# The first attention of an eight-step network: masks on GpSimd, one exp a head, the division on VectorE

## The chip, the cores and the metric

The kernel runs on one core of a Trainium2 chip. The metric is the device time of one launch in microseconds (us). TensorE multiplies matrices, ScalarE (ACT) applies functions, VectorE (DVE) does elementwise work and reductions, GpSimd (POOL) does elementwise work too, and SyncE (SP) issues the loads. Each engine works through its own list of instructions in order; semaphores tie the lists together.

## The reference, cut to what matters

The program is four layers of attention and feed-forward on x of 2 x 1024 x 256. The change touches the first attention alone: 16 heads of 64, 77 keys, a factor for every score and a mask.

```python
q = (queries @ Wq + bq)...; k = (keys @ Wk + bk)...; v = (values @ Wv + bv)...
att = jnp.einsum('bhqd,bhkd->bhqk', q, k) / jnp.sqrt(jnp.float32(D_K))
att = att * attention_weights            # (2, 16, 1024, 77)
att = jnp.where(attention_mask, -jnp.inf, att)
att = jax.nn.softmax(att, axis=-1)
out = jnp.einsum('bhqk,bhkd->bhqd', att, v)
...
return out @ Wo + bo
x = x + _L0_xattn_ref(_layernorm(x), ctx_1024, ctx_1024, fside, mask, ...)
```

## The kernel before

The weights are folded first: A (256 x 1232 per batch) turns a normalised input straight into all 16 heads' scores, and VO turns the 1232 probabilities of a row straight into the layer's output. Then 16 tiles of 128 rows go through the main loop. A tile's scores are 128 x 1232 (16 heads of 77) and come in three banks of PSUM: heads 0 to 5, 6 to 11, 12 to 15 (462, 462 and 308 columns; the list BANKS).

Each engine has a function body(t, u) that handles one step of several tiles at once, each at its own lag; `pipeline` writes the first six bodies out, puts the middle ones in a loop of two bodies a turn, and writes the last six out. In a written-out body indices and semaphore values are constants, in the loop they are computed by the engine's queue. The order of the work is the order of the statements.

- TensorE (pe_main): scores of bank 0; the transposition of the probabilities of an earlier tile (turn, L636) in three groups; the transposition of the next normalised input (turn_lnx, L605); the product with VO (L654); scores of banks 1 and 2 in between. The scores of a bank may overwrite PSUM when VectorE has taken it (sc_freed). A tile's scores start when the low part of its input is made (lnT_lo_taken).
- VectorE (dve_main): for tile t-3 each bank of scores times the factors (L715), after the third bank the mask for the whole tile (L723: mask times -1e30 plus scores) and the maxima of the 16 heads (L726); the low part of the transposed input (L737); for tile t-4 the sum of the exps (L742) and the reciprocal (L746); the residual add (L753) with statistics (L242); the normalisation (L763); the statistics of a next input (L769 to L774).
- GpSimd (pool_main): subtracts the maxima (L858, "shifted"), multiplies the exps by the reciprocals (L853, "probs_done"), and takes the root for the normalisation (L866).
- ScalarE (act_main): copies of transposed probabilities (L792, L794) and of the transposed input (L826), and one exp over the whole tile (L832).
- SP loads the factors for two tiles and the masks for four tiles at a time into two buffers each (sp_side_late, L382 and L388); a buffer is loaded anew when VectorE has counted the tiles that used it (sc_steps).

The other two attentions of this kind (the second and fourth layers) use the same functions with fside False. Between layers all engines meet in a barrier.

```python
                            eng.wait_ge(s["sc_freed"], 3 * (T0 + T) + 3)
                            ...
                                eng.scalar_tensor_tensor(out=v, in0=of_tile(mk, T, 0, H, CT), scalar=L.mask_value, in1=v,
                                                         op0=ALU.mult, op1=ALU.add).then_inc(s["sc_steps"], 1)
                                eng.wait_ge(s["sc_steps"], SC0 + NSC * T + 1)
                            eng.tensor_reduce(mx[:, i, :], v, AX, ALU.max).then_inc(s["sc_steps"], 1)
```

Of the kernel before, what the change touches and what calls it, by code (L numbers as in the profile page):

```python
# [24 lines left out]
P = 128  # L25
# [10 lines left out]
CT = 4  # L36
# [8 lines left out]
class Attention:  # L45


    def __init__(self, name, dims, biased, fside, mask_value, split_out):
# [3 lines left out]
        self.scale = float(self.hd) ** -0.5  # L52
# [5 lines left out]
def pipeline(eng, n, lead, step, body):  # L58

    for t in range(lead):  # L60
        body(t, t % step)
    with eng.Fori(0, (n - lead) // step) as i:
        for u in range(step):
            body(i * step + (lead + u), (lead + u) % step)
    for t in range(n, n + lead):
        body(t, t % step)
# [23 lines left out]
def build(nc, d, only=range(8)):  # L90
    ctx = ExitStack()
    with ctx:
# [218 lines left out]
        attention_tiles = {"tiles": 0, "means": 0, "sc_steps": 0, "split": 0}  # L311

        def attention(L):
# [51 lines left out]
            if L.mask_value is not None:  # L365
                s["side_loaded"] = sem(n + "side_loaded")
                if L.fside:
                    s["masks_loaded"] = sem(n + "masks_loaded")
                else:
                    s["mask_added"] = sem(n + "mask_added")  # L370
# [5 lines left out]
            T0, SC0 = attention_tiles["tiles"], attention_tiles["sc_steps"]  # L376
# [191 lines left out]
            NSC = 2 if L.fside else 1  # L568
# [105 lines left out]
            def dve_main(eng):  # L674
                eng.wait_ge(x_loaded, 16 * B)

                def body(t, u):
                    def low(k):
# [15 lines left out]
                        ins.then_inc(s["pT_lo_taken"], 1)  # L694
                    def of_scores(g):
# [23 lines left out]
                        if g == 2:  # L719
                            eng.wait_ge(s["sc_freed"], 3 * (T0 + T) + 3)  # L720
                            if L.fside:
                                eng.wait_ge(s["masks_loaded"], 16 * (T // CT + 1))
                                eng.scalar_tensor_tensor(out=v, in0=of_tile(mk, T, 0, H, CT), scalar=L.mask_value, in1=v,  # L723
                                                         op0=ALU.mult, op1=ALU.add).then_inc(s["sc_steps"], 1)
                                eng.wait_ge(s["sc_steps"], SC0 + NSC * T + 1)
                            eng.tensor_reduce(mx[:, i, :], v, AX, ALU.max).then_inc(s["sc_steps"], 1)  # L726

                    of_scores(0)
                    low(0)
                    low(1)  # L730
                    of_scores(1)
                    if live(t, 2, NT):
# [6 lines left out]
                    if live(t, 4, NT):  # L739
                        T, i = t - 4, u  # L740
                        eng.wait_ge(s["exp_done"], T0 + T + 1)
                        eng.tensor_reduce(sm[:, i, :], pr[i][:, 0:HK].rearrange("p (h k) -> p h k", k=S2), AX, ALU.add).then_inc(s["sum_steps"], 1)  # L742
                        eng.wait_ge(s["sum_steps"], 2 * (T0 + T) + 1)
                        if has_before(T, 2):
                            eng.wait_ge(s["probs_done"], T0 + T - 1)
                        eng.reciprocal(rs[:, i, :], sm[:, i, :]).then_inc(s["sum_steps"], 1)  # L746
                    low(2)
                    of_scores(2)
                    if live(t, 6, NT):
# [7 lines left out]
                    if L.fside and live(t, 1, NT):  # L757
# [7 lines left out]
                    if live(t, 0, NT):  # L765
# [8 lines left out]
                        eng.tensor_scalar(ve[:, i:i + 1], mv[:, i, 1:2], EPS, None, ALU.add).then_inc(s["ln_stats"], 1)  # L774
                if not L.fside and L.mask_value:
# [5 lines left out]
            def act_main(eng):  # L781
                def body(t, u):
# [13 lines left out]
                    def take_scores(g):  # L796
# [8 lines left out]
                        eng.activation(sc[i][:, h0 * S2:h1 * S2], psum[:, o:o + (h1 - h0) * S2], ACT.Copy).then_inc(s["sc_freed"], 1)  # L805
                    if not L.fside and live(t, 0, NT):
# [20 lines left out]
                    if live(t, 2, NT):  # L827
# [1657 lines left out]
```

## Time and profile before

| what | us |
|---|---|
| three runs | 1701.19, 1701.61, 1701.94 (median 1701.61) |
| profiled execution, its own time | 1704.35 |
| its span, first to last instruction | 1702.6 |
| main loop of the first attention, within the span | about 53 to 255 |
| there: VectorE busy | 163.2 |
| there: TensorE busy | 163.6 |
| there: GpSimd busy | 81.1 |
| there: ScalarE busy | 49.2 |

Times in the trace are counted from the start of the span. Overlapped instructions of one engine count once as busy, and the end of a matmul is modelled.

### The profile page before, as it was taken

What the parts mean: (1) busy time and instruction counts of PE and PEld (TensorE: products, weight loads), DVE (VectorE), ACT (ScalarE), POOL (GpSimd) and SP (SyncE); (2) the same over time, 40 slices, a digit from 0 to 9 for tenths busy, and PEclk for the clock granted to TensorE, in tenths of its full rate; (3) what the DMA queues carried; (4) which work ended last, traced back from release to release, by engine and by line L of the source; (5) the groups of instructions that cost most, each with busy time, mean ns of one, the idle gap of its engine ahead of it and who ended that gap; (6) DMA issues with size and microseconds to landing.
All of it is one profiled execution on the core that took longest, in us unless ns stands there. A gap on an engine that the chain in (4) does not pass through costs nothing.

```text
span 1702.6 us, 23578 instructions
## 1 busy us (share of the span) xinstructions
PE 1456.1 (86%) x7932; PEld 1107.4 (65%) x7932; DVE 1106.5 (65%) x2316; ACT 781.7 (46%) x1236; POOL 388.9 (23%) x288
## 2 busy tenths in 40 slices
PE   6788886999997799878789899899898995899555
PEld 5667665888887699866335555555555873789523
DVE  4588868656766477632665766656655556789786
ACT  1222224222221455521886887787783102444284
POOL 1244434422222265510010000000000000465302
PEclk9899997999998899989899999999999998899876
DMA  7421202000000200040000000000000001000001
GB/s 243 149 63 41 74 0 99 1 1 0 0 0 1 73 1 0 0 179 1 1 1 1 1 1 1 1 1 1 1 1 1 1 8 47 1 0 0 0 1 49
DMA packets 33381, 44.48 MB, mean 26 GB/s; under 512 B 11779, under 2 KB 29317, under 8 KB 30742
## 3 DMA queue, kind: packets, MB, share of 16 engines
q1 hardware_dynamic: 33302, 43.44, 7.7%
q8 instruction: 47, 0.77, 0.2%
q14 instruction: 32, 0.26, 0.1%
HBM read 41.34 MB, written 2.10 MB: 26 GB/s over the span
## 4 chain that ended last, share of the span: by engine, by line
PE 41%; issue 23%; DVE 20%; ACT 8%; POOL 6%; DVEq 1%; POOLq 1%; DMA 0%; ACTq 0%; SPq 0%
PE psum L275 7%; PE psum L276 6%; PE psum L277 6%; PE psum L1665 4%; PE psum L1714 4%; POOL f_h_lo L1224 3%; PE psum L1644 3%; DVE a_sm L742 2%; DVE a_sc L723 2%; PE psum L492 2%; PE psum L636 2%; ACT a_ring L1755 2%; ACT a_pr L832 1%; PE psum L484 1%; POOL a_sc L858 1%
## 5 line engine op out<-in xcount | busy, mean ns | idle before, releaser
L1762 ACT ACTIVATE a_ring<-a_fT,a_txt 128x512 f32<-128x512 f32 x306 | 194.3, 713 | 2.8 <-PE psum L1665 2.8
L1945 DVE TENSOR_SCALAR a_ring<-a_fT,a_txt 128x512 f32<-128x512 f32 x310 | 128.8, 482 | 86.0 <-PE psum L1665 85.5
L1755 ACT ACTIVATE a_ring<-a_ring 128x2048 f32<-128x2048 f32 (+1 forms) x80 | 146.8, 1854 | 32.9 <-DVE a_ring L1945 32.6
L1665 PE MATMUL psum<-a_ring,a_wide 128*32 128x512 f32 x1232 | 153.6, 602 | 8.5 <-ACT a_ring L1755 6.4
L853 POOL TENSOR_TENSOR a_pr<-a_pr,a_rs 128x1232 f32<-128x1232 f32 x48 | 108.0, 2250 | 166.7 <-DVE a_rs L746 166.7
L792 ACT ACTIVATE a_pT<-psum 128x512 fp32r<-128x512 f32 (+1 forms) x144 | 65.7, 490 | 171.8 <-PE psum L636 171.5
L1811 POOL TENSOR_TENSOR rstd<-ve,mhalf 128x4 f32<-128x4 f32 x12 | 13.0, 1084 | 554.0 <-DVE ve L1900 554.0
L858 POOL TENSOR_TENSOR a_sc<-a_sc,a_mx 128x1232 f32<-128x1232 f32 x48 | 108.3, 2256 | 62.4 <-DVE a_mx L726 56.0
L275 PE MATMUL psum<-a_A,a_lnT 128*128 (+2 forms) x288 | 116.9, 406 | 6.0 <-DVE a_lnT_lo L737 4.6
L1714 PE MATMUL psum<-f_wd,m_h 128*128 128x256 f32 x512 | 121.1, 379 | 0.3 <-DVE x L2025 0.2
L1714 PEld LDWEIGHTS psum<-f_wd,m_h 128*128 128x128 f32 x512 | 96.8, 189 | 16.4 <-issue 0.6
L276 PE MATMUL psum<-a_A_lo,a_lnT 128*128 (+2 forms) x288 | 104.5, 363 | 0.0
L277 PE MATMUL psum<-a_A,a_lnT_lo 128*128 (+2 forms) x288 | 104.0, 361 | 0.0
L1224 POOL TENSOR_TENSOR f_h_lo<-f_h,f_h_hi 128x512 fp32r<-128x512 f32 x48 | 63.7, 1327 | 173.5 <-ACT f_h_hi L1192 173.5
L275 PE MATMUL psum<-a_VO,a_pT 128*128 (+1 forms) x320 | 95.3, 298 | 7.5 <-DVE a_pT_lo L690 5.8
L275 PE MATMUL psum<-m_lnT,f_wg_hi 128*128 128x512 f32 x192 | 91.0, 474 | 6.7 <-DVE m_lnT_lo L1914 4.2
L1203 ACT ACTIVATE f_th<-psum 128x512 f32<-128x512 f32 x48 | 28.7, 598 | 144.4 <-PE psum L277 144.4
L1665 PEld LDWEIGHTS psum<-a_ring,a_wide 128*32 128x32 f32 x1232 | 33.7, 110 | 92.9 <-issue 62.2
L276 PE MATMUL psum<-a_VO_lo,a_pT 128*128 (+1 forms) x320 | 90.0, 281 | 0.0
L277 PE MATMUL psum<-a_VO,a_pT_lo 128*128 (+1 forms) x320 | 89.9, 281 | 0.0
L636 PE MATMUL psum<-ident,a_pr 128*128 128x128 f32 x480 | 71.9, 282 | 18.2 <-POOL a_pr L853 18.2
L742 DVE TENSOR_REDUCE a_sm<-a_pr 128x16 f32<-128x1232 f32 x48 | 68.8, 1434 | 26.1 <-ACT a_pr L832 25.8
(320 smaller groups left out, 3682.6 us busy)
## 6 DMA issues: line engine op xcount, KB each, us to landing
a_fs<-in_fside SPq DMA_DIRECT2D x8, 1232.0 KB, 6.5
a_mk<-in_mask SPq DMA_DIRECT2D x4, 616.0 KB, 9.1
a_wk<-in_a_Wk SPq DMA_DIRECT2D x2, 1024.0 KB, 4.9
a_wv<-in_a_Wv SPq DMA_DIRECT2D x2, 1024.0 KB, 7.0
a_wqT<-in_a_WqT SPq DMA_DIRECT2D x2, 1024.0 KB, 9.1
a_wo<-in_a_Wo SPq DMA_DIRECT2D x2, 1024.0 KB, 10.7
x<-in_x SPq DMA_DIRECT2D x2, 1024.0 KB, 13.7
f_wg<-in_f_wg SPq DMA_DIRECT2D x1, 2048.0 KB, 7.5
```

The source lines that it names most:

```text
L275: eng.matmul(out, w_hi, v_hi, start=start, stop=False, skip_group_check=True)
L276: eng.matmul(out, w_hi, v_lo, start=False, stop=False, skip_group_check=True)
L277: return eng.matmul(out, w_lo, v_hi, start=False, stop=stop, skip_group_check=True)
L636: ins = eng.transpose(psum[0:rows, o:o + P], pr[i][:, P * r:P * r + rows], ident[:])
L853: eng.tensor_tensor(v, v, rs[:, i, :].unsqueeze(2).broadcast_to([P, H, S2]), ALU.mult).then_inc(s["probs_done"], 1)
L858: eng.tensor_tensor(v, v, mx[:, i, :].unsqueeze(2).broadcast_to([P, H, S2]), ALU.subtract).then_inc(s["shifted"], 1)
L1224: eng.tensor_tensor(h_lo[m % 4][:], h[m % 2][:], h_hi[m % 4][:].bitcast(F32), ALU.subtract).then_inc(lo_done, 1)
L1665: ins = eng.matmul(bank(RHO)[32 * q:32 * q + 32], wide[:, e, 31 - r:63 - r], ring[i % RING][:, q, :], start=k == 0, stop=r == last and e = ...
L1714: ins = eng.matmul(bank(O0 + q // 2, D * (q % 2), D), h[j % 4][:, P * q:P * q + P], d3[:, k, :], start=k % 2 == 0 and q % 2 == 0, stop=k % ...
L1755: eng.activation(to[:, 0:len(ts), :], to[:, 0:len(ts), :], ACT.Tanh).then_inc(tanh_done, 1)
L1762: ins = eng.activation(to[:, q, :], fT[c % 2][:, e, :], ACT.Tanh, bias=txt[:, e, col:col + 1])
L1945: ins = eng.tensor_scalar(ring[i % RING][:, q, :], fT[c % 2][:, e, :], txt[:, e, col:col + 1], None, ALU.add)
```

## The change

For the first attention (fside True), and for it alone:

- GpSimd makes, for each tile, a float mask of +1e30 or 0 from the loaded bytes (mf, two buffers) and does the root; it no longer shifts or multiplies. Its 22 bodies are all written out.
- The scale of the scores is negated, so that scores come with the opposite sign and the mask is added.
- VectorE adds the mask bank by bank, and takes each bank's minima right after.
- ScalarE does one exp for each head, exp(minimum - score), with the minimum as bias; for heads 0 to 5 it also gives the sum (accum_out).
- VectorE sums the other ten heads (6 to 15), takes the reciprocals and multiplies the probabilities itself.
- The order of VectorE's body is another: the sum, the first bank, the division, then mask and minima of each bank in turn.
- sc_steps counts six steps a tile in place of two.

The other attentions' statements are put into functions and keep their order.

```diff
-        self.scale = float(self.hd) ** -0.5
+        self.scale = float(self.hd) ** -0.5 * (-1.0 if fside else 1.0)
...
+            if L.fside:
+                mf = [M(n + f"mf{i}", [P, HK]) for i in range(2)]
...
-            NSC = 2 if L.fside else 1
+            NSC = 6 if L.fside else 1
+            SUMMED = BANKS[1][1]
...
+                    def sum_of_exps():
...
+                        h0 = SUMMED if L.fside else 0
+                        eng.wait_ge(s["exp_done"], T0 + T + 1)
+                        eng.tensor_reduce(sm[:, i, h0:H], pr[i][:, h0 * S2:HK].rearrange("p (h k) -> p h k", k=S2), AX, ALU.add).then_inc(s["sum_steps"], 1)
...
-                            if L.fside:
-                                eng.wait_ge(s["masks_loaded"], 16 * (T // CT + 1))
-                                eng.scalar_tensor_tensor(out=v, in0=of_tile(mk, T, 0, H, CT), scalar=L.mask_value, in1=v,
-                                                         op0=ALU.mult, op1=ALU.add).then_inc(s["sc_steps"], 1)
...
+                    def mask(g):
...
+                        if g == 0:
+                            eng.wait_ge(s["mask_made"], T + 1)
+                        eng.wait_ge(s["sc_freed"], 3 * (T0 + T) + g + 1)
+                        eng.tensor_tensor(sc[i][:, part], sc[i][:, part], mf[i][:, part], ALU.add).then_inc(s["sc_steps"], 1)
+                        eng.wait_ge(s["sc_steps"], SC0 + NSC * T + 2 * g + 1)
+                        eng.tensor_reduce(mx[:, i, h0:h1], sc[i][:, part].rearrange("p (h k) -> p h k", k=S2), AX, ALU.min).then_inc(s["sc_steps"], 1)
...
+                    def divide():
...
+                        eng.wait_ge(s["sum_steps"], 2 * (T0 + T) + 2)
+                        eng.tensor_tensor(v, v, rs[:, i, :].unsqueeze(2).broadcast_to([P, H, S2]), ALU.mult).then_inc(s["probs_done"], 1)
...
+                    if L.fside:
+                        sum_of_exps()
+                        of_scores(0)
+                        divide()
+                        mask(0)
+                        of_scores(1)
+                        mask(1)
+                        lower_input()
+                        of_scores(2)
+                        mask(2)
+                        add_output()
+                        normalise_input()
+                        input_statistics()
...
+                    def exps(g):
...
+                        eng.wait_ge(s["sc_steps"], SC0 + NSC * T + 2 * g + 2)
+                        for k in range(h0, h1):
+                            at = slice(k * S2, (k + 1) * S2)
+                            if k < SUMMED:
+                                ins = eng.activation(pr[i][:, at], sc[i][:, at], ACT.Exp, bias=mx[:, i, k:k + 1], scale=-1.0, accum_out=sm[:, i, k:k + 1])
+                            else:
+                                ins = eng.activation(pr[i][:, at], sc[i][:, at], ACT.Exp, bias=mx[:, i, k:k + 1], scale=-1.0)
...
                     take_pT(2)
                     take_scores(2)
+                    for g in range(3):
+                        exps(g)
...
+                    if L.fside and live(t, 2, NT):
+                        T, i = t - 2, u
+                        eng.wait_ge(s["masks_loaded"], 16 * (T // CT + 1))
+                        if has_before(T, 2):
+                            eng.wait_ge(s["sc_steps"], SC0 + NSC * (T - 1))
+                        eng.tensor_scalar(mf[i][:].rearrange("p (h k) -> p h k", k=S2), of_tile(mk, T, 0, H, CT), -L.mask_value, 1.0, ALU.mult, ALU.mult).then_inc(s["mask_made"], 1)
-                pipeline(eng, NT, 6, 2, body)
+                pipeline(eng, NT, NT if L.fside else 6, 2, body)
```

## Rows read from the trace of the kernel before

**Rows 1.** Busy time by engine, steady stretch: us, busy (instructions) each, then granted clock.

```profile
93.00:210.00 117.00, 95.71 (x480) 80.91 (x479) 102.44 (x146) 29.58 (x58) 49.89 (x30) 0.94 0.25 65
```

**Rows 2.** Timeline of VectorE: start, us, engine, line; maxima of tiles 0, 3, 12, 15.

```profile
61.26 0.64 DVE L715 TENSOR_TENSOR a_sc<-psum,a_fs 128x462 f32<-128x462 f32 x1 [1.26 <-PE psum L277]
...
64.32 1.44 DVE L726 TENSOR_REDUCE a_mx<-a_sc 128x16 f32<-128x1232 f32 x1
...
96.03 1.44 DVE L726 TENSOR_REDUCE a_mx<-a_sc 128x16 f32<-128x1232 f32 x1
...
204.23 1.44 DVE L726 TENSOR_REDUCE a_mx<-a_sc 128x16 f32<-128x1232 f32 x1
...
237.71 1.44 DVE L726 TENSOR_REDUCE a_mx<-a_sc 128x16 f32<-128x1232 f32 x1
```

**Rows 3.** Timeline of VectorE, one tile in the loop.

```profile
100.97 1.19 DVE L715 TENSOR_TENSOR a_sc<-psum,a_fs 128x462 f32<-128x462 f32 x2 [0.29 <-issue]
102.08 0.41 DVE L737 TENSOR_TENSOR a_lnT_lo<-psum,a_lnT 128x256 fp32r<-128x256 f32 x1
102.41 1.43 DVE L742 TENSOR_REDUCE a_sm<-a_pr 128x16 f32<-128x1232 f32 x1
...
104.07 0.48 DVE L715 TENSOR_TENSOR a_sc<-psum,a_fs 128x308 f32<-128x308 f32 x1
105.05 2.70 DVE L723 SCALAR_TENSOR_TENSOR a_sc<-a_mk,a_sc 128x1232 f32<-128x1232 f32 x1 [0.49 <-DVE a_sc L715]
107.78 1.44 DVE L726 TENSOR_REDUCE a_mx<-a_sc 128x16 f32<-128x1232 f32 x1
109.13 0.41 DVE L753 TENSOR_TENSOR x<-x,psum 128x256 f32 x1
...
110.03 1.66 DVE L763 TENSOR_SCALAR a_lnx<-x,mv,rstd 128x255 f32 x1
111.61 0.41 DVE L769 BATCH_NORM_STATS2 tile_stats<-x 128x6 f32 x1
...
112.28 0.15 DVE L774 TENSOR_SCALAR ve<-mv 128x1 f32<-128x1 f32 x1
113.28 1.19 DVE L715 TENSOR_TENSOR a_sc<-psum,a_fs 128x462 f32<-128x462 f32 x2 [0.85 <-issue]
```

**Rows 4.** Two lines' instructions: duration in ns min/median/max, first and last start.

```profile
L723 DVE SCALAR_TENSOR_TENSOR a_sc<-a_mk,a_sc x16: 1444/2692/3259, 62.8 to 234.4; 128x1232 f32<-128x1232 f32 x10, 128x1232 f32<-128x1232 uint8 x6
...
L763 DVE TENSOR_SCALAR a_lnx<-x,mv,rstd x16: 405/1662/1768, 54.9 to 218.0; 128x255 f32 x10, 128x255 f32<-128x255 f32 x6
```

**Rows 5.** Timeline of GpSimd beside the tile of rows 3.

```profile
104.20 2.25 POOL L853 TENSOR_TENSOR a_pr<-a_pr,a_rs 128x1232 f32<-128x1232 f32 x1 [2.79 <-DVE a_rs L746]
109.29 2.25 POOL L858 TENSOR_TENSOR a_sc<-a_sc,a_mx 128x1232 f32<-128x1232 f32 x1 [2.85 <-DVE a_mx L726]
112.51 0.55 POOL L866 TENSOR_TENSOR rstd<-ve,mhalf 128x1 f32<-128x1 f32 x1 [0.97 <-DVE ve L774]
```

**Rows 6.** Groups by line and shape, whole span: count, busy us, mean ns, idle before.

```profile
L2335 DVE TENSOR_TENSOR x<-x,f_ot 128x1024 f32<-128x1024 f32 x4 | 4.9, 1225 | 0.1
...
L1971 DVE TENSOR_REDUCE a_g<-a_prod 128x4 f32<-128x320 f32 x8 | 3.4, 465 | 0.0
...
L832 ACT ACTIVATE a_pr<-a_sc 128x1232 f32<-128x1232 f32 x48 | 59.0, 1229 | 8.9 <-POOL a_sc L858 8.9
...
L1772 ACT ACTIVATE a_g<-a_g,a_bc 128x4 f32<-128x4 f32 x8 | 1.9, 288 | 6.3 <-DVE a_g L1974 6.3
```

**Rows 7.** One line's instructions: GpSimd's mask of the fourth layer's attention.

```profile
L846 POOL TENSOR_SCALAR a_ma<-a_mk x1: 1224/1224/1224, 1444.6 to 1444.6; 128x1232 f32<-128x1232 uint8 x1
```

**Rows 8.** Timeline of ScalarE, two short activations with a bias.

```profile
925.51 0.47 ACT L1772 ACTIVATE a_g<-a_g,a_bc 128x4 f32<-128x4 f32 x2
```

**Rows 9.** Timeline of TensorE, the last tile's first transposition.

```profile
246.87 1.09 PE L636 MATMUL psum<-ident,a_pr 128*128 128x128 f32 x8 [2.47 <-POOL a_pr L853]
```

**Rows 10.** DMA issues of the page: size each, us to landing.

```profile
a_fs<-in_fside SPq DMA_DIRECT2D x8, 1232.0 KB, 6.5
```

More of the change, by code:

```diff
@@ L61, in pipeline @@
         body(t, t % step)
[L62 to L65, printed above, removed]
+    if n > lead:
+        with eng.Fori(0, (n - lead) // step) as i:
+            for u in range(step):
+                body(i * step + (lead + u), (lead + u) % step)
+    for t in range(n, n + min(lead, 6)):
         body(t, t % step)
@@ L728, in body @@
[L728 to L732, printed above, removed]
+                            eng.tensor_reduce(mx[:, i, :], v, AX, ALU.max).then_inc(s["sc_steps"], 1)
+                    def mask(g):
+                        if not live(t, 3, NT):
+                            return
+                        T, i = t - 3, 1 - u
+                        o, h0, h1 = BANKS[g]
+                        part = slice(h0 * S2, h1 * S2)
+                        if g == 0:
[4 more added lines that the diff above has]
+                        eng.tensor_reduce(mx[:, i, h0:h1], sc[i][:, part].rearrange("p (h k) -> p h k", k=S2), AX, ALU.min).then_inc(s["sc_steps"], 1)
@@ L738, in body, with add_output @@
                                           lnT[i][:].rearrange("p a n -> p (a n)").bitcast(F32), ALU.subtract).then_inc(s["lnT_lo_taken"], 1)
[L739 to L749, printed above, removed]
+                    def add_output():
+                        if not live(t, 6, NT):
+                            return
                         T, i = t - 6, u
@@ L756, in body, with normalise_input @@
                             statistics(eng, T)
-                    if L.fside and live(t, 1, NT):
+                    def normalise_input():
+                        if not live(t, 1, NT):
+                            return
                         T, i = t - 1, 1 - u
@@ L774, in body @@
                         eng.tensor_scalar(ve[:, i:i + 1], mv[:, i, 1:2], EPS, None, ALU.add).then_inc(s["ln_stats"], 1)
+                    if L.fside:
[12 more added lines that the diff above has]
+                    else:
+                        of_scores(0)
+                        low(0)
+                        low(1)
+                        of_scores(1)
+                        lower_input()
+                        sum_of_exps()
+                        low(2)
+                        of_scores(2)
+                        add_output()
+                        input_statistics()
                 if not L.fside and L.mask_value:
@@ L826, in body @@
                         eng.activation(lnT[i][:].rearrange("p a n -> p (a n)"), bank(7, 0, KT * P), ACT.Copy).then_inc(s["lnT_taken"], 1)
-                    if live(t, 2, NT):
+                    if not L.fside and live(t, 2, NT):
                         T, i = t - 2, u
-                        eng.wait_ge(s["shifted"], T0 + T + 1)
+                        eng.wait_ge(s["shifted"], SH0 + T + 1)
                         if has_before(T, 2):
@@ L848, in body @@
                 def body(t, u):
-                    if live(t, 4, NT):
+                    if not L.fside and live(t, 4, NT):
                         T, i = t - 4, u
@@ L853, in body @@
                         eng.tensor_tensor(v, v, rs[:, i, :].unsqueeze(2).broadcast_to([P, H, S2]), ALU.mult).then_inc(s["probs_done"], 1)
-                    if live(t, 3, NT):
+                    if not L.fside and live(t, 3, NT):
                         T, i = t - 3, 1 - u
```

37 lines of the change are left out of this document (32 added, 5 removed).

## The prediction

> **What bounds the kernel now.** Only the first attention changes, so I first cut the time into stages and ask which engine sets the pace there. In its steady stretch VectorE is busy 102.4 of 117 us, TensorE 95.7, GpSimd 49.9, ScalarE 29.6 [rows 1]. The ends of VectorE's row maxima mark the tiles: tile 0 at 64.32 + 1.44 = 65.76, tile 3 at 97.47, tile 12 at 205.67, tile 15 at 239.15 [rows 2]. So nine tiles between 3 and 12 take 108.2 us, 12.02 each; per tile TensorE needs 95.7/9.73 = 9.8 and ScalarE 3.0.
>
> One tile of VectorE's own order [rows 3] shows the same: hardly a gap, except 0.49 before the mask step (L723) and 0.85 or 0.29 at a body's end. So VectorE's instructions are the cycle. Two of them are far longer than their work. The mask step takes 2.70 here and 1.44 at its shortest; the normalisation (L763) 1.66 against 0.41 [rows 4]. Beside each stands a GpSimd instruction: L853 runs 104.20 to 106.45 under the mask step, which ends 1.30 later; L858 runs 109.29 to 111.54 under the normalisation, which ends 0.15 later [rows 5]. VectorE stood still until GpSimd was through.
>
> **The change part by part, per tile of a steady body.** Removed: GpSimd's shift and its multiplication (2.25 each), the 2.70 mask step, one whole-tile maximum, the whole-tile sum, the single exp. Added, with their prices:
>
> A reduction costs 1.43 us for 1232 columns [rows 3] and 0.465 for 320 [rows 6], 1.06 ns a column: 0.94 for the 770 columns of the ten heads that are still summed, 0.61 for 462, 0.45 for 308. An operation on two SBUF tensors costs 1.225 for 1024 columns [rows 6]; at the same slope 1.44 for 1232, 0.63 for 462, 0.47 for 308. An instruction that waits for the one before starts 0.03 after its end (L723 to L726), one that does not starts 0.09 before its end (L726 to L753) [rows 3].
>
> In VectorE's new order: sum 0.97 and reciprocal 0.20 (0.23 with the wait between them, as L742 to L715 shows), first bank times factors 0.55, division 1.35: 3.07. Mask and minimum of bank 0: 0.66 + 0.52 = 1.18, to 4.25. Bank 1: 0.67 + 1.18, to 6.10. Low part of the input (L737) 0.33, to 6.43. Bank 2: 0.51 + 0.50 + 0.36 = 1.37, to 7.80. Output add with its statistics 0.90 (L753 to L763), normalisation without GpSimd beside it 0.33, next input's statistics 0.82 (L769 to the end of L774): 9.85. The gap at the end of a body, 0.85 or 0.29, mean 0.57: 10.42. The 0.49 gap goes with the mask's addresses, which move to GpSimd, whose bodies are written out; address work for the factors now stands behind the short reciprocal, and some of the new waits may show. I take 0.15 for these, an estimate between nothing and the old 0.49, nearer to the low end because new waits stand behind instructions of half a microsecond. **Cycle 10.6 us**, from 10.4 to 10.9.
>
> What must stay hidden under it:
>
> ScalarE. A biased activation of 4 columns lasts 0.288 [rows 6], two in a row 0.47 [rows 8], so 0.18 from start to start; a column costs (1.229 - 0.288)/1228 = 0.00077 [rows 6]. One of 77 columns makes 0.24 to 0.25, and 16 make 4.0. The trace has no accumulator output. Its cost a lies between nothing and a whole short biased instruction, 0.288; I take 0.1. So S = 16e + 6a is 4.0 to 5.7, I take 4.6. Exps of bank 0 may start at 4.4 in the body; even all of S behind that ends at 10.1, before the next body's sum. ScalarE had 9 us free per tile. The transposed copies queued behind the exps are needed by TensorE only after the next input's transposition; TensorE's 9.8 us hold them.
>
> GpSimd. Its mask for a tile follows the root (L866) of the same body and must be there at 3.2 in VectorE's next body. The nearest row has the same operation, kinds and size, 1.22 (L846) [rows 7], but reads one flat run, the new one 16 rows of 77 bytes; bounds 1.22 and a two-input instruction's 2.25 [rows 5]. I take 1.22. From the start of VectorE's ve (L774) 0.23 + 0.55 + 0.03 + 1.22 = 2.03 to its end [rows 5]; the division starts 0.15 + 0.57 + 0.15 + 1.72 = 2.6 after the same point. No overlap.
>
> The Trainium skill speaks against the change here: its page "SBUF — State Buffer", section "SBUF: two separate sides", calls the pair of SBUF ports that VectorE and GpSimd share an exclusive lock, which an instruction of VectorE with two SBUF inputs also takes. The 2.70 and 1.66 above agree [rows 3, 4]. The change gives VectorE four such instructions a tile in place of one; by that rule the sum stands while none of the four meets GpSimd's mask, and where one does it becomes that of the first rival.
>
> TensorE. Scores of a tile start when the low input is made (6.4 in the body); all its work of a body is 9.8 and the next such point comes 10.6 later. Slack 0.8, at the mean clock 0.94 of this stretch (1.0 is 2.4 GHz) [rows 1].
>
> DMA. Two tiles' factors land in 6.5 us [rows 10]; two tiles now take 21 us. The buffers are freed by the same per-tile count as before. In the code SP's queue issues nothing else there, and the masks, now needed by GpSimd some 4 us earlier than by VectorE, are asked for two bodies ahead; nothing to pay.
>
> Negating the scale costs nothing: L430 multiplies by a number anyway. The other two attentions keep their order.
>
> **The sum.** Tile 0: bank 1 is multiplied at 61.26, waiting for TensorE [rows 2]; from there 0.67 + 1.18 + 0.33 + 1.37 + 0.09 = 3.64, so 64.9, not 65.76. Filling bodies have no loop gap and at first no output add: 9.85 - 0.90 = 8.95; with a short wait for the exps 9.1, where (97.47 - 65.76)/3 = 10.6 were [rows 2]. Tile 3's has the add and the first loop addresses: 10.25. Tile 3 then ends at 64.9 + 9.1 + 9.1 + 10.25 = 93.35 (before 97.47, gain 4.1). Nine times 10.6: tile 12 at 188.75 (205.67, gain 16.9). Draining: to tile 13 7.80 + 0.90 + 0.33 + 0.82 + 0.85 = 10.7; to tile 14 9.05; to tile 15 8.4 (no low input): 216.9 (239.15, gain 22.3).
>
> After the last maximum the old kernel needed 7.72 us until TensorE's transposition at 246.87 [rows 9]: shift, exp, sum, reciprocal, multiplication. Now: four exps 1.1, sum 0.97, reciprocal 0.28, division 1.44 and 0.05 to hand over: 3.84. Gain 3.9. All that follows waits for this in order and shifts. Total gain 26.1. The profiled span of 1702.6 becomes 1676.5; the median 1701.61, which lies 1.0 below that span (the profiled execution itself is 1704.35), becomes 1675.5. **I forecast 1676 us.** With cycles of 10.4 to 10.9, and the filling up to 0.7 a tile worse because TensorE's 9.8 don't fit into 9.1, it goes from 1673 to 1680.
>
> **Rivals.**
>
> *GpSimd's mask meets the division.* If the 16 short rows cost 2.25, the mask ends 3.06 after ve; in the loop the division would stand 0.5 longer, in the filling bodies, without loop gap, 1.1: 9 x 0.5 + 3 x 1.1 = 8, so 1684. For it: rows 4, VectorE does stand still. Against: the count of elements is that of L846, with one input.
>
> *ScalarE becomes the bound, and the kernel slower.* The next sum waits for the exps and the mask of bank 0 follows the sum, so the cycle is at least 4.4 + S + 0.1. The sixteen intervals break even at (173.4 + 0.85 + 3.9)/15 = 11.87 us a tile, where 173.4 is old tile 0 to 15 [rows 2]; that is S = 7.4. If exps don't overlap at all, e = 0.288 + 73 x 0.00077 = 0.344, and an accumulator costs as much as an exp, S = 22 x 0.346 = 7.6, the cycle 12.1, and 15 x 0.24 = 3.6 us are lost: 1705. For it: no accumulator in the trace. Against: two short biased activations took 0.47, not 0.58 [rows 8].
>
> *TensorE becomes the bound.* At a clock of 0.85, not 0.94, its 9.8 become 10.8 and, with the hand-over, cycles near 11.2: 12 x 0.6 = 7, so 1683. For it: the slack is 0.8 where it was 2.2. Against: the mean of 0.94 was measured with that larger idle time, and nothing in the row says that less of it costs clock.
>
> *The change does little*: would need both VectorE savings, stall and length, to be absent; the stall is gone with L853 and L858, so only through a rival above.
>
> **Numbers.** Forecast 0.62; mask meets division 0.15; TensorE 0.08; ScalarE 0.15, of which 0.03 still faster, 0.04 within 0.2% (3.4 us, about what the measurement tells from no change) and 0.08 slower. Faster 0.62 + 0.15 + 0.08 + 0.03 = 0.88, same 0.04, slower 0.08. The range takes the forecast's own 1673 to 1680, four more below (no stray waits, gaps of 0.29 throughout: 9 x 0.4), and the first and third rivals with room above them: 1669 to 1692.
>
> **What would show it.** Right: row minima of one bank 10.6 us apart in the loop; normalisation back at 0.41; division near 1.44 with GpSimd idle; a GpSimd mask near 1.22 ending before it; ScalarE near 8 us per tile and idle before the sum. Wrong: a division or mask step over 2 us; VectorE idle before the sum, released by an exp; VectorE idle before a bank's product, released by TensorE; gaps over 0.2 between mask and minimum, which would mean that queue work, not elements, sets the pace.

## The result, and the profile after

The changed kernel takes 1678.63 us (median of 4 runs, 1676.12 to 1679.39) where the kernel before, run beside it, took 1701.78: a ratio of 0.9856 with a 95% interval of 0.9836 to 0.9876. That is 1.4% faster, 2.6 us from the forecast of 1676. The profiled execution has a time of its own of 1679.39 and a span of 1677.6, 25.0 less than before.

Groups by line and shape, VectorE, the whole first attention (50 to 240 us): count, busy us, mean ns, idle before.

```profile
L760 DVE TENSOR_TENSOR a_pr<-a_pr,a_rs 128x1232 f32<-128x1232 f32 x16 | 23.1, 1442 | 0.0
L750 DVE TENSOR_TENSOR a_sc<-a_sc,a_mf 128x462 f32<-128x462 f32 x32 | 21.4, 669 | 0.7
...
L706 DVE TENSOR_REDUCE a_sm<-a_pr 128x10 f32<-128x770 f32 x16 | 15.2, 951 | 4.2 <-ACT a_pr L877 2.5 <-issue 1.4
L750 DVE TENSOR_TENSOR a_sc<-a_sc,a_mf 128x308 f32<-128x308 f32 x16 | 7.7, 479 | 0.5
...
L791 DVE TENSOR_SCALAR a_lnx<-x,mv,rstd 128x255 f32 x10 | 4.0, 398 | 0.0
```

Against [rows 4] the two stalls are gone: the mask is three adds of 0.67, 0.67 and 0.48 in place of 2.69, the normalisation 0.40 in place of 1.66. The division is the 1.44 forecast.

Timeline of VectorE: the last bank's minima of tiles 0, 3, 12 and 15, the marks that answer to [rows 2]; then GpSimd's mask and VectorE's division in two tiles of the loop, one for each of its two bodies, answering to [rows 5].

```profile
63.99 0.47 DVE L752 TENSOR_REDUCE a_mx<-a_sc 128x4 f32<-128x308 f32 x1
...
93.14 0.47 DVE L752 TENSOR_REDUCE a_mx<-a_sc 128x4 f32<-128x308 f32 x1
...
187.45 0.47 DVE L752 TENSOR_REDUCE a_mx<-a_sc 128x4 f32<-128x308 f32 x1
...
216.62 0.47 DVE L752 TENSOR_REDUCE a_mx<-a_sc 128x4 f32<-128x308 f32 x1
```

```profile
106.80 1.22 POOL L949 TENSOR_SCALAR a_mf<-a_mk 128x1232 f32<-128x1232 uint8 x1
...
117.52 1.22 POOL L949 TENSOR_SCALAR a_mf<-a_mk 128x1232 f32<-128x1232 uint8 x1
```

```profile
108.56 1.43 DVE L760 TENSOR_TENSOR a_pr<-a_pr,a_rs 128x1232 f32<-128x1232 f32 x1
109.91 0.63 DVE L750 TENSOR_TENSOR a_sc<-a_sc,a_mf 128x462 f32<-128x462 f32 x1
110.58 0.63 DVE L752 TENSOR_REDUCE a_mx<-a_sc 128x6 f32<-128x462 f32 x1
...
118.82 1.43 DVE L760 TENSOR_TENSOR a_pr<-a_pr,a_rs 128x1232 f32<-128x1232 f32 x1
```

The marks end at 64.46, 93.61, 187.92 and 217.09. Nine tiles of the loop take 94.31 us, 10.48 each (12.02 before). The mask is done at 108.02, 0.54 before the division; in the loop's other body, at 118.74, only 0.08 before it.

Busy time by engine in the steady stretch, as in [rows 1].

```profile
93.00:190.00 97.00, 85.87 (x468) 74.15 (x467) 88.42 (x190) 61.32 (x253) 15.93 (x19) 1.00 0.31 79
```

VectorE is busy 88.4 of 97, and TensorE's granted clock is 1.00, its upper level of 2.4 GHz, where the mean was 0.94.

Stage by stage, where the span's 25.0 us went (before, after, from the marks, [rows 2] and [rows 9]):

| stage | before | after | gain | forecast gain |
|---|---|---|---|---|
| to tile 0's mark | 65.76 | 64.46 | 1.3 | 0.9 |
| tile 0 to 3 | 31.71 | 29.15 | 2.6 | 3.3 |
| tile 3 to 12 | 108.20 | 94.31 | 13.9 | 12.8 |
| tile 12 to 15 | 33.48 | 29.17 | 4.3 | 5.3 |
| tile 15 to TensorE's last first transposition | 7.72 | 8.34 | -0.6 | 3.9 |
| from there to the start of the last output add | 7.94 | 6.19 | 1.8 | 0 |
| behind the attention | | | 1.8 | 0 |

So the sum came out by two errors that cancel: the end of the attention gave 4.5 less than forecast, and 3.6 came in stages of which the forecast said nothing, some 3.2 of it from TensorE's clock (1.7 in the last product, where the kernel before had a granted clock of 0.57, and 1.5 behind the attention, below). This is read from one execution of each kernel; by the medians the gain is 23.2, near the 23.5 by which the first router score (below) moves. Timeline of TensorE at the end: products, and the last tile's first transposition at 225.43, answering to [rows 9].

```profile
219.10 2.87 PE L659 MATMUL psum<-a_VO,a_pT 128*128 128x256 f32 x8 [2.21 <-ACT a_pT L848]
...
222.20 3.40 PE L659 MATMUL psum<-a_VO,a_pT 128*128 128x256 f32 x12
225.43 1.04 PE L641 MATMUL psum<-ident,a_pr 128*128 128x128 f32 x8
```

Timeline of ScalarE beside it: the first exp of tile 15 with the read of its accumulator, the ten exps without one, and the copies of tile 14.

```profile
213.91 0.36 ACT L875 ACTIVATE a_pr<-a_sc,a_mx 128x77 f32<-128x77 f32 x1 [0.85 <-DVE a_mx L752]
214.18 0.19 ACT L875 ACTIVATION_READ_ACCUMULATOR a_pr<-a_sc,a_mx 128x1 f32 x1
...
215.98 2.59 ACT L877 ACTIVATE a_pr<-a_sc,a_mx 128x77 f32<-128x77 f32 x10
218.48 1.05 ACT L848 ACTIVATE a_pT<-psum 128x512 f32<-128x512 f32 x2
```

The copies of tile 14 stand in ScalarE's queue behind all 16 exps of tile 15. TensorE waits 2.21 for them, and then runs tile 14's product at a granted clock of 0.76 and 0.82, the means of two stretches:

```profile
218.00:222.00 4.00, 2.90 (x10) 2.33 (x11) 3.29 (x5) 1.53 (x5) 0.00 (x0) 0.76 0.01 4
222.00:226.00 4.00, 4.00 (x20) 3.45 (x20) 0.49 (x2) 0.44 (x2) 0.00 (x0) 0.82 0.00 0
```

The product's two parts take 2.87 and 3.40; at full clock they are 1.99 and 2.76 (e6, below). The probabilities of tile 15 were ready at 221.32, 4.2 after the minima and near the forecast 3.84, but TensorE was not.

### The profile page after: what moved, and what is told of

The parts are those of the page before. It is cut to its first block, busy times and chain, and to the rows that moved or that the text cites. A ratio compares the mean times of both kernels' runs of the same rounds, so it can differ in the third digit from the quotient of the medians.

```text
span 1677.6 us, 24029 instructions
## 1 busy us (share of the span) xinstructions
PE 1444.0 (86%) x7932; PEld 1100.4 (66%) x7932; DVE 1097.9 (65%) x2396; ACT 837.0 (50%) x1572; POOL 337.3 (20%) x272
## 4 chain that ended last, share of the span: by engine, by line
PE 42%; issue 23%; DVE 19%; ACT 9%; POOL 5%; DVEq 1%; DMA 1%; POOLq 0%; SPq 0%; ACTq 0%
PE psum L276 8%; PE psum L277 7%; PE psum L278 7%; PE psum L1749 4%; PE psum L1798 4%; POOL f_h_lo L1308 3%; PE psum L1728 3%; DVE a_sm L706 2%; PE psum L641 2%; PE psum L494 2%; ACT a_ring L1839 2%; PE psum L486 1%; DVE a_sc L750 1%; ACT a_ring L1846 1%; DVE f_lnx L1003 1%
## 5 line engine op out<-in xcount | busy, mean ns | idle before, releaser
L276 PE MATMUL psum<-a_A,a_lnT 128*128 (+2 forms) x288 | 115.5, 401 | 24.9 <-DVE a_lnT_lo L769 23.5
L930 POOL TENSOR_TENSOR a_pr<-a_pr,a_rs 128x1232 f32<-128x1232 f32 x32 | 72.0, 2251 | 118.3 <-DVE a_rs L710 118.3
L641 PE MATMUL psum<-ident,a_pr 128*128 128x128 f32 x480 | 71.3, 281 | 11.1 <-POOL a_pr L930 11.1
L2109 DVE SCALAR_TENSOR_TENSOR x<-psum,f_cw,x 128x256 f32<-128x256 f32 x128 | 54.1, 478 | 40.1 <-PE psum L1798 40.1
L276 PEld LDWEIGHTS psum<-a_A,a_lnT 128*128 128x128 f32 x288 | 56.7, 197 | 35.9 <-issue 19.7
## 6 DMA issues: line engine op xcount, KB each, us to landing
x<-in_x SPq DMA_DIRECT2D x2, 1024.0 KB, 12.8
```

The lines of the kernel that those rows point to most:

```text
L276: eng.matmul(out, w_hi, v_hi, start=start, stop=False, skip_group_check=True)
L641: ins = eng.transpose(psum[0:rows, o:o + P], pr[i][:, P * r:P * r + rows], ident[:])
L930: eng.tensor_tensor(v, v, rs[:, i, :].unsqueeze(2).broadcast_to([P, H, S2]), ALU.mult).then_inc(s["probs_done"], 1)
```

## The experiments

Three marks recur: a tile (mean of tiles 3 to 12 by the minima's ends, or one tile where said), the start of the first router score behind the attention (279.46 before, 255.93 after; free of what comes behind it, but not of the start: tile 0's mark moves by up to 1.5 between kernels that take the mask bank by bank), and the median.

| kernel | a tile, us | router score at | median, us | ratio to before, 95% |
|---|---|---|---|---|
| after | 10.48 | 255.93 | 1678.63 | 0.9856 [0.9836, 0.9876] |
| e1 | 11.01 | 262.13 | 1684.44 | 0.9891 [0.9874, 0.9907] |
| e2 | 13.7 | 311.02 | 1733.64 | 1.0184 [1.0167, 1.0201] |
| e3 | 11.19 | 265.64 | 1686.53 | 0.9906 [0.9889, 0.9922] |
| e4 | 13.6 | 308.45 | 1731.66 | 1.0167 [1.015, 1.0184] |
| e5 | 10.03 | 253.76 | 1673.19 | 0.9838 [0.982, 0.9856] |
| e6 | 10.48 | 253.77 | 1676.61 | 0.9852 [0.9835, 0.9869] |
| e7 | 10.02 | 249.99 | 1672.99 | 0.9832 [0.9818, 0.9845] |
| e8 | 10.55 | 255.86 | 1678.06 | 0.9859 [0.9844, 0.9874] |
| e9 | 9.79 | 248.85 | 1671.90 | 0.9824 [0.9806, 0.9842] |
| e10 | 9.79 | 246.59 | 1670.24 | 0.9813 [0.9797, 0.9829] |
| e11 | 10.96 | 261.64 | 1682.93 | 0.9887 [0.9869, 0.9906] |
| e12 | 9.59 | 245.17 | 1670.47 | 0.9814 [0.9795, 0.9832] |

Medians of these kernels hold to some 3 us (half the width of the intervals), so neighbours are told apart by the two marks, each of one profiled execution. Of the expected times those of e2 and e4 failed by far (below); e5, e7, e9, e10 and e12 came out 1 to 3 us above their ranges, e3, e6 and e11 0.4 to 1.1 under theirs.

### e1: the division back on GpSimd

```
                         of_scores(0)
-                        divide()
                         mask(0)
...
-                    if not L.fside and live(t, 4, NT):
+                    if live(t, 4, NT):
```

> The kernel after, with the division back on GpSimd (its other work stays). In the trace of after a body of VectorE takes 10.48 us, the division 1.35 of them. Theory, the two engines exclude each other: GpSimd multiplies from the reciprocal on, 1.3 to 3.6 us in the body; VectorE wants its first mask step, two SBUF inputs, at 1.8 and stands until 3.6. It saves 1.35 and loses 1.8: body 10.9, time 1683 to 1687, the first mask step of a tile 2.3 to 2.5 us instead of 0.63. Rival, an engine pays for its own instructions alone: body 9.1 to 9.3 (TensorE's work), time near 1661, mask steps 0.63.

Timeline of VectorE, then of GpSimd, in one tile of e1.

```profile
120.91 2.67 DVE L750 TENSOR_TENSOR a_sc<-a_sc,a_mf 128x462 f32<-128x462 f32 x1
```

```profile
120.84 2.25 POOL L929 TENSOR_TENSOR a_pr<-a_pr,a_rs 128x1232 f32<-128x1232 f32 x1
```

The multiplication begins 0.07 before the mask's add, and the add of 0.63 ends 0.49 after it: VectorE stood for the whole of it, as in [rows 4, 5]. 1.35 us of work left VectorE, 2.04 and 1.48 of standing in turn came in its place, and the tile went from 10.48 to 11.01. Exclusion, not length alone, is what the change removed.

### e2: mask, minima and exps once a tile

```
-            NSC = 6 if L.fside else 1
+            NSC = 2 if L.fside else 1
...
+                        h0, h1 = 0, H
-                        mask(0)
                         of_scores(1)
-                        mask(1)
```

The one mask step left, behind the third bank, takes all 16 heads.

> The kernel after, with the mask and the minima taken once for the whole tile, behind the third bank. VectorE's own instructions get shorter by some 0.6 us a tile (one start instead of three). Theory, the banks are there to hide the 16 exps: minima ready 8.0 us in the body, exps 4.6 behind them, so the next sum waits until 12.6: body 12.6 in place of 10.48, time 1705 to 1712, VectorE idle before the sum released by an exp. Rival, only the sum of VectorE's own instructions counts: body 9.9, time near 1670.

Timeline of VectorE, ScalarE and TensorE in one tile of e2.

```profile
136.68 0.95 DVE L706 TENSOR_REDUCE a_sm<-a_pr 128x10 f32<-128x770 f32 x1 [2.78 <-ACT a_pr L875]
```

```profile
131.99 0.36 ACT L873 ACTIVATE a_pr<-a_sc,a_mx 128x77 f32<-128x77 f32 x1 [4.06 <-DVE a_mx L752]
...
136.56 1.05 ACT L846 ACTIVATE a_pT<-psum 128x512 f32<-128x512 f32 x2
```

```profile
137.32 3.54 PE L659 MATMUL psum<-a_VO,a_pT 128*128 x8 [2.80 <-ACT a_pT L846]
```

Slower than before the change, and by more than expected. The wait of the sum for the exps was foreseen (2.5 to 2.8). What was not: the 4.6 us of exps, begun only after the last minimum, stand before the copies that TensorE's product needs, the product begins 2.8 late, takes 3.54 for 1.99, and the next scores come late in turn (VectorE waited another 1.02 for them).

### e3: GpSimd's mask made longer

GpSimd writes 14 of the 16 heads' mask once more into a spare tile, ahead of the real one.

```
+                        eng.tensor_scalar(mf_too[i][:].rearrange("p (h k) -> p h k", k=S2), of_tile(mk, T, 0, H - 2, CT), -L.mask_value, 1.0, ALU.mult, ALU.mult)
```

> The kernel after, with GpSimd making 14 of a tile's 16 heads of mask once more into a spare tile first, 1.06 us. Theory, the two engines exclude each other: in after the mask ends 0.3 to 0.5 us before the division starts; 1.1 later it holds the division up by 0.6 to 0.8 in the loop and by 1 in the written-out bodies: time 1687 to 1692, divisions of 2 us and more. Rival, no exclusion for an instruction with two SBUF inputs: the mask itself is wanted only 1.4 us after the division starts, so nothing: 1677 to 1680, divisions 1.43.

Timeline of VectorE and of GpSimd in e3.

```profile
123.24 2.36 DVE L761 TENSOR_TENSOR a_pr<-a_pr,a_rs 128x1232 f32<-128x1232 f32 x1
```

```profile
123.09 1.22 POOL L951 TENSOR_SCALAR a_mf<-a_mk 128x1232 f32<-128x1232 uint8 x1
```

The mask begins 0.15 before the division; that stretches by 0.93. A mean division is 1.86 (1.44 in the changed kernel), a tile 11.19, the time 8 us up. That is the prediction's first rival, brought about by a mask 1.16 longer: it would have cost what was said (8 us), and in the changed kernel the margin against it is 0.5 us in one body of the loop and 0.08 in the other.

### e4: the biased exps alone, on the kernel before

The kernel before, with GpSimd's shift removed and 16 biased exps behind the whole-tile extremum; the multiplication stays on GpSimd.

```
-                    if live(t, 2, NT):
+                    if not L.fside and live(t, 2, NT):
...
+                        for k in range(H):
+                            at = slice(k * S2, (k + 1) * S2)
+                            ins = eng.activation(pr[i][:, at], sc[i][:, at], ACT.Exp, bias=mx[:, i, k:k + 1], scale=-1.0)
```

> The kernel before, with one part of the change alone: 16 exps a tile with the extreme as bias in place of GpSimd's shift and the one exp. Mask, sum and multiplication stay as they were. Theory: with the shift gone nothing runs beside the normalisation, which falls from 1.66 to 0.41; the mask step still meets GpSimd's multiplication and stays near 2.7. Body 12.0 - 1.25 = 10.8, time 1682 to 1688 (exps hidden behind 4 us of VectorE's other work, perhaps 0.5 short). Rival, the long durations are not GpSimd's doing: normalisation stays 1.66 and the time 1700 to 1705.

Timeline of VectorE and ScalarE in e4, from one tile into the next.

```profile
126.86 0.48 DVE L715 TENSOR_TENSOR a_sc<-psum,a_fs 128x308 f32<-128x308 f32 x1 [2.21 <-PE psum L277]
127.84 1.44 DVE L723 SCALAR_TENSOR_TENSOR a_sc<-a_mk,a_sc 128x1232 f32<-128x1232 f32 x1 [0.49 <-DVE a_sc L715]
...
131.56 0.40 DVE L763 TENSOR_SCALAR a_lnx<-x,mv,rstd 128x255 f32 x1
...
136.23 0.42 DVE L737 TENSOR_TENSOR a_lnT_lo<-psum,a_lnT 128x256 fp32r<-128x256 f32 x1 [2.06 <-ACT a_lnT L826]
```

```profile
130.87 4.10 ACT L842 ACTIVATE a_pr<-a_sc,a_mx 128x77 f32<-128x77 f32 x16 [4.88 <-DVE a_mx L726]
134.88 1.05 ACT L792 ACTIVATE a_pT<-psum 128x512 f32<-128x512 f32 x2
135.83 0.37 ACT L826 ACTIVATE a_lnT<-psum 128x256 fp32r<-128x256 f32 x1
```

My expectation failed by 45 us. The stall did go (normalisation 0.40), and the mask step, which I had left near 2.7, fell to 1.44 as well, since GpSimd's multiplication was over (126.98) before it began. But 4.1 us of exps in one lump stand before both the copies of the probabilities and that of the next input; VectorE waits 2.1 for the latter and 2.2 for the scores that TensorE makes behind the former. With e2 this shows what the prediction had not priced: in this order of ScalarE's queue the biased exps are payable because the mask and minimum go bank by bank, so that ScalarE begins while VectorE is still at the next bank. A lump placed behind the copies was not run.

### e5 and e11: more and fewer sums on ScalarE

```
-            SUMMED = BANKS[1][1]
+            SUMMED = H       # e5
+            SUMMED = 0       # e11
```

In e5 VectorE's sum goes with it, and the reciprocal waits for the exps itself.

> All 16 exps accumulate their sum on ScalarE (before: 6), and VectorE's sum of 0.95 us a tile goes; the reciprocal alone is left. Theory A (VectorE's own instructions set the loop, and ScalarE has room): a tile falls from 10.5 to 9.6-9.9 us, the sixteen tiles by 8-14 us, so 1665 to 1671. Rival B (ScalarE's exps are as late as VectorE is free: the lump grows by 10 x 0.09 = 0.9 us, and the reciprocal, and with it the division, waits for the last exp as the sum did at the third tile, and TensorE's product then stands behind later copies): what VectorE saves comes back as waits before the reciprocal or before scores x factors, and the time is within 3 us of 1679, or above.

> The other way from e5: VectorE sums all 16 heads (about 1.44 us instead of 0.95), ScalarE's exps carry no accumulation (4.0 us instead of 4.6). Theory A (VectorE's own instructions are the loop): a tile grows by 0.4 to 0.5 us, sixteen tiles by 6 to 8 us: 1684 to 1687. The division comes 0.5 us later, clear of GpSimd's mask, which may give 0 to 1 us back. Rival B (the accumulations are what makes the exps late and the sum wait): shorter exps take the wait from the sum, the time is within 2 us of 1679.

e11: VectorE's sum is 1.43, a tile 10.96, 0.48 more, as Theory A says; the time rose by 4 us, less than its 6 to 8. e5: a tile fell by 0.45 only, though 0.95 left VectorE. Timeline of VectorE in e5, two tiles of the loop:

```profile
127.47 0.25 DVE L709 RECIPROCAL a_rs<-a_sm 128x16 f32<-128x16 f32 x1 [0.49 <-ACT a_pr L880]
...
128.59 1.62 DVE L765 TENSOR_TENSOR a_pr<-a_pr,a_rs 128x1232 f32<-128x1232 f32 x1
...
138.16 2.08 DVE L765 TENSOR_TENSOR a_pr<-a_pr,a_rs 128x1232 f32<-128x1232 f32 x1
```

The division comes half a microsecond earlier and meets GpSimd's mask: 1.62 and 2.08 in turn, 0.41 over its price. Half the saving went back, most of it through the port that the two engines share.

### e6 and e7: the copies first, at the end

In the step where the last tile's exps run, the copies of tile 14 are put before the last bank's exps; e7 is e5 with this.

```
...
                     for g in range(3):
+                        if g == 2 and L.fside and isinstance(t, int) and t == NT:
+                            take_pT(0, 1)
+                            take_pT(1, 1)
                         exps(g)
```

> Only behind the loop, in the last full step: ScalarE copies the transposed probabilities of the last tile but one before the last bank's exps of the last tile, not behind all 16. Theory A (the tail came out 4.5 us longer than forecast since TensorE was still in the product of the last tile but one, which waited 2.2 us for these copies): the last tile's first transposition ends 1 to 2.5 us earlier against the minima of its last bank, and the time falls by 1 to 2 us, to 1677-1678. Rival B (the copies only change places with exps, which then come late by the same 1.9 us): probabilities are ready 1 to 2 us later and the time stays within 0.7 us of 1679.

> e5 and e6 together. If both theories hold, the gains add: 1663 to 1670. If the exps stand in the way in both, nothing is added to e5.

Timeline of TensorE at the end of e6, against the rows at 219.10 to 225.43 above.

```profile
217.93 1.99 PE L659 MATMUL psum<-a_VO,a_pT 128*128 128x256 f32 x8 [1.22 <-ACT a_pT L848]
...
219.98 2.76 PE L659 MATMUL psum<-a_VO,a_pT 128*128 128x256 f32 x12
222.58 1.04 PE L641 MATMUL psum<-ident,a_pr 128*128 128x128 f32 x8
```

The wait falls from 2.21 to 1.22, the product keeps its full clock, and the last tile's first transposition comes 5.67 after the minima, not 8.34. The probabilities are ready at 222.10, 5.2 after the minima where it was 4.2, since the last exps now stand behind the copies; TensorE is still the later of the two and goes from the product to the transposition without a wait. The router score stands 2.2 earlier, in e7 3.8 earlier than in e5 (0.8 of it from the start of the attention). The medians say 2.0 and 0.2.

Why the medians need not say the same: behind the attention the feed-forward has a stage of its own with two lengths. From the first f_h to the first f_cwT_lo it takes 11.2 in after, e3, e4, e5, e9, e10, and 12.8 in before, e1, e2, e6, e7, e8, e12 (12.5 in e11). Busy time by engine there, first e6, then after:

```profile
268.00:270.00 2.00, 2.00 (x6) 1.57 (x5) 0.23 (x1) 1.08 (x3) 0.94 (x1) 0.50 0.00 0
```

```profile
260.00:264.00 4.00, 3.91 (x11) 3.16 (x12) 3.90 (x4) 0.60 (x1) 0.00 (x0) 0.63 0.01 4
...
270.00:272.00 2.00, 2.00 (x10) 1.63 (x9) 0.39 (x1) 1.85 (x4) 1.10 (x1) 1.00 0.00 0
```

In the long one TensorE's clock lies at 0.50, its lower level of 1.2 GHz, for some 3 us right after a wait of 2.8 (3.7 in the kernel before, 1.7 in the changed one, where the clock stays up) for VectorE. In the short ones the same 3 us at the lower level come some 8 us earlier, in after from 261 to 264, while VectorE still sets the pace, and cost nothing. So 1.5 of the 25.0 us of the profiled pair are of this stage, and no work of the change runs there. Behind it, from the first f_cwT_lo to the end of the span, where no edit reaches, the profiles still differ by 5 us, from 1393.8 (e11) to 1399.0 (e4, e5, e12), though before and after agree (1398.7 each). What makes that difference no run shows, and a gain of 1 to 4 us by a mark can be lost in it.

### e8: the mask taken from its bytes by VectorE

GpSimd's mask instruction is left out.

```
-                        eng.tensor_tensor(sc[i][:, part], sc[i][:, part], mf[i][:, part], ALU.add).then_inc(s["sc_steps"], 1)
...
+                        eng.scalar_tensor_tensor(out=v, in0=of_tile(mk, T, h0, h1, CT), scalar=-L.mask_value, in1=v,
+                                                 op0=ALU.mult, op1=ALU.add).then_inc(s["sc_steps"], 1)
```

> VectorE takes the mask straight from its bytes, bank by bank, in one instruction with the add (as the kernel before did for a whole tile), and GpSimd makes no masks. Theory A (GpSimd's masks are beside the path, and what they cost is the few meetings on the port with VectorE's two-input work, 1.0 us of VectorE's time at the thirteenth tile): the mask steps stay at 0.63 and 0.48 us, the meetings go (-1 to -2 us), and three more addresses to be formed in each loop tile cost 0.1 to 0.25 us each at the most over nine tiles (0 to +6): 1677 to 1685. Rival B (the masks made by GpSimd are what makes the mask step cheap): the step from bytes takes 0.1 ns an element more or worse, or the queue stalls for each address: over 1690.

Groups by line and shape, e8.

```profile
L751 DVE SCALAR_TENSOR_TENSOR a_sc<-a_mk,a_sc 128x462 f32<-128x462 f32 x20 | 12.7, 637 | 1.2
```

The step from bytes costs what the add of two floats costs, 0.64. The one meeting of the changed kernel that cost it 1 us (below) is gone, which gives 1.1; the new addresses show as 0.09 each before two of a loop tile's mask steps, tile 0's mark comes 1.2 later, and the time is the same. That GpSimd makes the masks gains nothing that these runs can tell.

### e9, e10 and e12: the mask out of the way

e9 is e5 with the mask made as soon as the tile before has its minima; e10 adds e6's copies; e12 is e10 with the mask behind the next normalisation.

```
+                    def make_mask(ready):
...
+                            eng.wait_ge(s["sc_steps"], SC0 + NSC * ready)
+                        if t < NT and ready == t - 2:            # e12 alone
+                            eng.wait_ge(s["ln_done"], T0 + t)    # e12 alone
...
+                    between = L.fside and live(t, 2, NT) and t >= 4
+                    if between:
+                        make_mask(t - 2)
...
                        eng.tensor_tensor(rstd[:, i:i + 1], ve[:, i:i + 1], mhalf[:, 0:1], ALU.pow).then_inc(s["ln_rstd"], 1)
```

> e5 with GpSimd's mask moved: from the third tile on it is made as soon as the minima of the tile before are there, while VectorE has 3.6 us without a two-input instruction on SBUF alone, instead of behind the reciprocal root. Theory A (e5 gave only 0.45 us of the 0.95 us a tile that VectorE saved, since the division came 0.5 us earlier and met the mask: 1.62 and 2.08 us in turn, where 1.44 is its price alone; and the thirteenth tile's mask step lost 1.0 us in the same way): divisions 1.44 us in every tile, a tile 9.5 to 9.7 us in the loop, the thirteenth 10.0, so 4 to 6 us under e5: 1667 to 1669. Rival B (TensorE, busy 9.5 us of the 10.03 us of e5's tile, is the bound already, and VectorE would only wait for scores): divisions 1.44 us, yet a tile of 9.9 us or more and a time of 1672 or more. Rival C (the mask now meets the statistics or the normalisation): those get longer by 0.3 us or more, the time is that of e5.

> e9 with e6's order of copies at the end. The copies alone gave 2.0 us at most and nothing that could be told on top of e5, so 1665 to 1669, at or under e9 by 0 to 2 us; above e9 by over 1 us if the exps of the last bank, which now come behind the copies, set the last tile.

> e10 with the mask made one step later: GpSimd waits for the normalisation of the next input (e9's mask, started behind the minima, met it: 0.71 us instead of 0.40), and has then some 2.2 us until the division. Theory A (the meetings on the port are all that e9 still loses): normalisation back at 0.40, division still 1.44, mask step still 0.63, so tiles of 9.2 and 9.85 us in turn instead of 9.50 and 10.15, some 2.8 us over nine tiles: 1666 to 1669. Rival B (TensorE, busy 9.5 us of e9's mean tile of 9.8, is the bound from here): the prices fall as said, but VectorE waits before scores x factors by as much and a tile stays at 9.8. Rival C (the reciprocal root now stands behind the mask and makes the next normalisation late, or the mask reaches the division): division over 1.5 us, and the time of e10 or more.

Groups by line and shape, VectorE: e9's division and normalisation, then e12's normalisation.

```profile
L765 DVE TENSOR_TENSOR a_pr<-a_pr,a_rs 128x1232 f32<-128x1232 f32 x16 | 22.9, 1433 | 0.0
...
L796 DVE TENSOR_SCALAR a_lnx<-x,mv,rstd 128x255 f32 x10 | 7.1, 713 | 0.0
```

```profile
L796 DVE TENSOR_SCALAR a_lnx<-x,mv,rstd 128x255 f32 x10 | 4.0, 398 | 0.0
```

In e9 the division is back at 1.43 in every tile, but the normalisation now stands 0.31 (0.71 for 0.40): Theory A and Rival C both, a net 9.79 a tile. e12 ends that meeting too, and a tile is 9.59, somewhat above the 9.2 and 9.85 expected in turn (9.38 and 9.84). What holds the shorter tiles there is TensorE, as far as the trace shows it. Busy time, steady stretch of e12, and two rows of its TensorE:

```profile
93.00:181.00 88.00, 86.54 (x459) 73.33 (x458) 79.45 (x176) 67.45 (x345) 15.94 (x18) 1.00 0.33 87
```

```profile
119.66 2.75 PE L659 MATMUL psum<-a_VO,a_pT 128*128 x12
122.37 0.47 PE L276 MATMUL psum<-a_A,a_lnT 128*128 x1
```

TensorE is busy 86.5 of 88 at full clock, and in every second tile, the one of 9.38, goes from the product to the next scores without a wait. In the tiles of 9.84 TensorE waits 0.3 for VectorE's low input, and VectorE 0.5 for the last exps. Rival B of e12 holds in part; no run made TensorE's own work shorter. e10 and e12 are the fastest kernels of this study, 1670.2 and 1670.5, 8 us under the change, their intervals clear of its interval; the 1.4 us by which e12's router score comes earlier than e10's is not seen in the median; in the profiled execution the 1.6 of the longer feed-forward stage and 3.3 behind it stand against it.

## Why the prediction was right, point by point

- **Stalls.** Right. VectorE's two stalls went with GpSimd's two-input instructions; e1 brings one back, at the first mask step (2.67 and 2.12 in turn for 0.63).
- **Prices on VectorE.** Right to 0.02 us: division 1.44, sum 0.95, minima 0.63 and 0.47, adds 0.64 and 0.48, normalisation 0.40.
- **Cycle 10.6.** 10.48, in the range. The body at a loop's end pays its gap before the sum (0.34) and before the factors (0.22 to 0.57), the other one only the latter.
- **Exps.** e = 0.25 and a = 0.09, from the rows at 213.91 to 218.48: 4.6, the value taken. The read of the accumulator is a row of 0.19 that mostly lies under the next exp. In the steady loop no sum waited for ScalarE. Its 61.32 us in 97 are 6.6 a tile, not the "near 8" named as a sign: 3.0 and 4.6 make 7.6, but the 3.0 still held the single exp of 1.23 [rows 6], which goes.
- **Filling bodies.** Two at 9.13 where 9.1 was said, but tile 3 took 10.88, not 10.25: the sum waited 1.41 for exps that began only at 80.52, behind copies waiting for TensorE. TensorE had waited 5.29 for VectorE's low input and then, from 72 to 76, ran at a granted clock of 0.50.

```profile
85.21 0.95 DVE L706 TENSOR_REDUCE a_sm<-a_pr 128x10 f32<-128x770 f32 x1 [1.41 <-ACT a_pr L877]
```

- **GpSimd's mask 1.22 and no meeting.** Right in the loop, but more narrowly than the sum has it. From ve to the division it gives 2.6 by a mean gap of 0.57; it was 2.64 in one body and 2.18 in the other, where the mask ended 2.10 after ve. At tile 13, as the loop ends, GpSimd makes two masks in a row; the second stands behind the division and then holds the mask step up, 1.64 for 0.63:

```profile
190.59 3.58 POOL L949 TENSOR_SCALAR a_mf<-a_mk 128x1232 f32<-128x1232 uint8 x2
```

```profile
191.56 1.54 DVE L760 TENSOR_TENSOR a_pr<-a_pr,a_rs 128x1232 f32<-128x1232 f32 x1
193.02 1.64 DVE L750 TENSOR_TENSOR a_sc<-a_sc,a_mf 128x462 f32<-128x462 f32 x1
```

That tile took 11.03, not 10.7. So the exclusion works in both directions: GpSimd waits for VectorE's division, VectorE for GpSimd's mask. This is what the Trainium skill, page "SBUF — State Buffer", section "SBUF: two separate sides", states of the shared ports; e1, e3, e5 and e9 agree with it, e9 (0.71 for 0.40) for the one-input normalisation too.

- **TensorE's slack.** Right in direction: its clock rose to 1.00 rather than falling, so the third rival did not come, and its idle time of 1.2 a tile (11.1 of 97; 0.8 was said) is that slack. e12 uses it up.
- **The end, 3.84 from the last minima to TensorE.** The failed term. 8.34 was measured. VectorE's and ScalarE's chain took 4.2 where 3.84 was costed, as ScalarE was still at earlier exps and the sum waited 0.72. The rest is that "All that follows waits for this" was wrong: TensorE was still in the tile before, held by copies behind 16 exps and then by its clock. That copies behind the exps cost nothing, since "TensorE's 9.8 us hold them", was right in the loop; at the end there are no further scores to hold them. e6 shows it: with the copies first it is 5.67.
- **Not costed.** TensorE's clock in the last product (3.68 in the kernel before for 1.99) and in the feed-forward stage, together 3.2 us in the change's favour in this pair of profiles. That they made up for the failed term is chance.

What stays open: whether the clock's part holds as an average over runs, since each profile is one execution; and the median of e7 (0.2 under e5's, where the marks give 3.8, of which 0.8 is the start, and the feed-forward stage takes back 1.6). That of e11 (4.3 over the changed kernel's) agrees with its marks, which give 5.7, 1.1 of it from the start.

## What to carry to other kernels

Where an engine takes over small work from another, ask what stands behind it in its queue: the same 16 exps cost nothing in the loop when begun bank by bank, and 55 us in one lump (e2), since copies that TensorE needed stood behind them. Moving work off GpSimd pays twice if its instruction shared the port with VectorE; what stays there should be placed beside VectorE's reductions and PSUM reads, and its place checked again whenever VectorE's order gets shorter. The end of a pipeline is to be costed by every engine's last two tiles, not by the chain of the last tile alone.

## What the runs showed of the hardware

- Beside GpSimd's mask, VectorE's sum (0.95, changed kernel), statistics (0.43, e9) and the factors' product from PSUM (0.64, changed kernel) kept their time; what stood were the two-input instructions on SBUF alone and the normalisation: the division (up to 2.36 for 1.44, e3), the mask step (1.64 for 0.63, tile 13 of the changed kernel), the normalisation (0.71 for 0.40, e9).
- An accumulating exp of 77 columns starts every 0.34 us, a plain one every 0.25, though either row is 0.34 to 0.36 long (changed kernel).
- VectorE reads a mask of bytes in a two-input instruction as fast as one of floats: 0.64 for 462 columns (e8).
